# A graph layer: zero matmuls first, x loaded later, one selection moved, and smaller last output chunks

**Trace summary.** How to read it: one execution, slowest core, us unless ns; L and a number is a source line. 1 busy time by engine, 2 the same in 40 slices (tenths; PEclk the granted TensorE clock), 3 DMA queues, 4 the chain that set the end, 5 groups by cost and what they waited for, 6 DMA issues and landing times.

```text
span 650.7 us, 25442 instructions
## 1 busy us (share of the span) xinstructions
PE 624.6 (96%) x10256; PEld 381.9 (59%) x10256; DVE 518.8 (80%) x914; ACT 588.2 (90%) x691; POOL 432.0 (66%) x425
## 2 busy tenths in 40 slices
PE   5998999999999999999999999999999999998991
PEld 4854565555555555565556555555555555555671
DVE  5438888888888888888888888888888888886785
ACT  3357999999999999999999999999999999994564
POOL 3057777777777777777777777777777777772000
PEclk9998999999999999999999999999999999999997
DMA  8695453444444443434344444444343434331022
GB/s 256 251 292 168 117 166 116 129 117 127 129 118 129 116 134 114 129 117 133 113 131 117 130 115 127 124 127 129 113 133 117 129 114 133 115 99 34 25 91 86
DMA packets 40767, 83.92 MB, mean 129 GB/s; under 512 B 8228, under 2 KB 19647, under 8 KB 40743
## 3 DMA queue, kind: packets, MB, share of 16 engines
q0 software_dynamic: 19968, 54.55, 28.1%
q1 hardware_dynamic: 20775, 29.07, 14.6%
HBM read 77.11 MB, written 6.48 MB: 128 GB/s over the span
## 4 chain that ended last, share of the span: by engine, by line
POOL 65%; issue 20%; PE 8%; DMA 2%; DVE 2%; ACT 1%; SPq 1%; POOLq 0%; ACTq 0%; DVEq 0%
POOL msg L332 65%; PE psum L498 3%; PE psum L548 3%; PE psum L679 2%; DMA xT_sb<-in_xT 1%; DMA msg<-h_table,src_sb 1%; DVE stats L972 0%; DVE a L911 0%; DVE z L967 0%; DMA h_table<-h_sb 0%; ACT z L461 0%; PE psum L521 0%; DVE msg L805 0%; ACT e L439 0%; POOLq L75 0%
## 5 line engine op out<-in xcount | busy, mean ns | idle before, releaser
L332 POOL DMA_INDIRECT msg<-h_table,src_sb x416 | 425.6, 1023 | 157.4 <-issue 126.4
L536 PE MATMUL psum<-m_sb,a 128*32 128x256 f32 x6656 | 380.0, 380 | 0.6 <-DVE a L774 0.5
L536 PEld LDWEIGHTS psum<-m_sb,a 128*32 128x32 f32 x6656 | 211.3, 111 | 125.9 <-issue 2.5
L797 DVE SCALAR_TENSOR_TENSOR e<-e,psum 128x1024 f32<-128x1024 f32 (+1 forms) x105 | 127.2, 1211 | 84.9 <-ACT e L377 84.8
L805 DVE TENSOR_TENSOR msg<-e,msg 128x1024 f32<-128x1024 f32 (+1 forms) x105 | 127.0, 1209 | 6.2 <-DMA msg<-h_table,src_sb 6.0
L774 DVE SCALAR_TENSOR_TENSOR a<-e,psum 128x1024 f32<-128x1024 f32 x104 | 126.3, 1214 | 0.7 <-issue 0.7
L521 PE MATMUL psum<-att,m_sb 64*128 64x256 f32 x832 | 117.8, 402 | 3.0 <-DMA att<-in_attrT 3.0
L377 ACT ACTIVATE e<-e,half_one 128x1024 f32<-128x1024 f32 (+1 forms) x105 | 118.7, 1131 | 0.0
L357 ACT ACTIVATE e<-e,half_one 128x1024 f32<-128x1024 f32 x104 | 118.5, 1140 | 0.1
L352 ACT ACTIVATE e<-psum 128x1024 f32<-128x1024 f32 x104 | 106.4, 1023 | 11.2 <-PE psum L521 11.2
L370 ACT ACTIVATE psum<-m_bias 128x1024 f32<-128x1024 f32 x104 | 106.9, 1028 | 10.6 <-PE psum L505 7.7
(11 more groups left out here) (71 smaller groups left out, 232.3 us busy)
## 6 DMA issues: line engine op xcount, KB each, us to landing
att<-in_attrT SPq DMA_DIRECT2D x52, 256.0 KB
msg<-h_table,src_sb POOLq DMA_INDIRECT x416
z<-in_x SPq DMA_DIRECT2D x1, 3200.0 KB, 15.3
h_table<-h_sb SPq DMA_DIRECT2D x12, 256.0 KB, 3.3
out<-z SPq DMA_DIRECT2D x5, 512.0 KB
xT_sb<-in_xT SPq DMA_DIRECT2D x1, 1152.0 KB, 10.4
xT_sb<-in_xT SPq DMA_DIRECT2D x2, 512.0 KB, 6.3
xT_sb<-in_xT SPq DMA_DIRECT2D x1, 1024.0 KB, 8.0
```

What stands on the lines that cost most here:

```text
L332: pool.indirect_dma_start(msg[:, g % 4, j * F:(j + 1) * F], None, h1_table, bass.IndirectOffsetOnAxis(src_sb[:, t:t + 1], 0))\
L536: last = nc.tensor.matmul(u2[b][c:c + TWIN, h, j * F:(j + 1) * F], a1[:, b, e0 + c:e0 + c + TWIN], m2_sb[:, kf, :], start=False, stop=(kf ...
L797: nc.vector.scalar_tensor_tensor(out=e, in0=e, scalar=LN_MAX, in1=u2_part(b, half), op0=ALU.min, op1=ALU.max).then_inc(wf_ready, 1)
```

**Starting point.**

| | before |
|---|---|
| median of 3 runs (lowest to highest) | 654.51 us (652.38 to 655.49) |
| the profiled execution's own time; its span | 652.47 us; 650.7 us |
| busy: TensorE, ScalarE, VectorE, GpSimd | 96%, 90%, 80%, 66% |
| load of `x` into `z`, issued at 35.51 us | 3,200 KB, 15.3 us to landing |
| DMA moved 30 to 40, 40 to 50, 50 to 60 us | 205, 359, 147 GB/s |
| granted TensorE clock 40 to 50, 50 to 60 us | 1.00, 0.83 |

**Task.**

```python
h1 = h @ aw_W + aw_b
C = 0.5 * (jnp.cos(edge_weight * (PI / CUTOFF)) + 1.0)
Wf = ssp(ssp(edge_attr @ m1_W + m1_b) @ m2_W + m2_b)   # ssp(x) = softplus(x) - log 2
Wf = Wf * C[:, None]
msg = h1[src] * Wf
agg = jax.ops.segment_sum(msg, dst, num_segments=n_nodes)
out = ssp(agg @ o1_W + o1_b) @ o2_W + o2_b
...
x = _layernorm(x + out, axis=-1)
```

**Modification.** It has five parts. Nine matmuls of zeros run on TensorE before its first real one, and the zeros are written first on VectorE. The first piece of `xT` is halved. The load of `x` is issued after the attributes of the fourth round of groups (3 of 26, counted from 0) and not right after the `h1` table; the addition of `o2`'s bias to it is done two tiles at a time in the second half of the group loop, which is split in two on VectorE. The last group's selection is built between its first half filter and its message. Stage three has 8 chunks of 3, 4, 4, 4, 4, 3, 2 and 1 tiles, and the last two are normalized after all sums.

```diff
-        XT_CUTS = [0, 512, 1024, 2048, NP]
+        XT_CUTS = [0, 256, 512, 1024, 2048, NP]
...
+        SIZES = [3, 4, 4, 4, 4, 3, 2, 1]
...
@@ SyncE
-            for i in range(4):
+            for i in range(5):
...
-            sp.dma_start(z[:, :, :], x.rearrange("(t p) f -> p t f", p=P)).then_inc(x_loaded, 16)
-
             def attributes(q, k):
...
             sp.dma_start(o2_sb[:, :, :], o2_W.rearrange("(k p) f -> p k f", p=P)).then_inc(o_loaded, 16)
+            sp.dma_start(z[:, :, :], x.rearrange("(t p) f -> p t f", p=P)).then_inc(x_loaded, 16)
             with sp.Fori(4, NG // UNROLL) as q:
@@ TensorE
+            pe.wait_ge(zeros_ready, 1)
+            for _ in range(9):
+                nc.tensor.matmul(psum[:, 0, :], zeros_bf[:, 0:P], zeros_bf[:, :], start=True, stop=True)
             pe.wait_ge(aw_loaded, 16)
@@ VectorE
+            nc.vector.memset(zeros_bf[:, :], 0.0).then_inc(zeros_ready, 1)
             nc.vector.memset(m1_sb[:, :], -LN2).then_inc(m1_filled, 1)
...
-                if fits and edge and s == NG - 1:
-                    match_own(s, k)
-                    place_own(s, k)
-                    weigh_own(s, k)
...
-                for half in range(2):
-                    filt(g, k, half)
-                    message(g, k, g // UNROLL, half)
+                filt(g, k, 0)
+                if fits:
+                    match_own(g, k)
+                    place_own(g, k)
+                    weigh_own(g, k)
+                message(g, k, g // UNROLL, 0)
+                filt(g, k, 1)
+                message(g, k, g // UNROLL, 1)
...
-                with dve.Fori(1, NG // UNROLL - 1) as q:
+                pairs = NG // UNROLL - 1 - NTILES // 2
+                with dve.Fori(1, pairs) as q:
                     for k in range(UNROLL):
                         step(q * UNROLL + k, k, fits, q)
-                    residual(q - 1)
-                residual(NTILES - 1)
+                with dve.Fori(pairs, NG // UNROLL - 1) as q:
+                    for k in range(UNROLL):
+                        step(q * UNROLL + k, k, fits, q)
+                    residual((q - pairs) * 2, 2)
+                if NTILES % 2:
+                    residual(NTILES - 1, 1)
```

More of the change, by code:

```diff
@@ L71, in gnn_resnorm_kernel @@
     H1_BEFORE_M1 = 8
-    CHUNKS = (NTILES + TILES - 1) // TILES
-    assert KF == 2 and NG % UNROLL == 0 and NG // UNROLL - 1 == NTILES and N + WIN <= NP + WIN and NWIN * WIN == NP
+    CHUNKS = 8
+    assert KF == 2 and NG % UNROLL == 0 and NG // UNROLL - 2 > NTILES // 2 and N + WIN <= NP + WIN and NWIN * WIN == NP
     with ExitStack() as ctx:
@@ L163, in gnn_resnorm_kernel @@
         o_loaded = sem("o_loaded")
-        XT_CUTS = [0, 512, 1024, 2048, NP]
-        xT_loaded = [sem(f"xT_loaded{i}") for i in range(4)]
+        XT_CUTS = [0, 256, 512, 1024, 2048, NP]
+        xT_loaded = [sem(f"xT_loaded{i}") for i in range(5)]
         x_loaded = sem("x_loaded")
@@ L170, in gnn_resnorm_kernel @@
         m1_filled = sem("m1_filled")
+        zeros_ready = sem("zeros_ready")
         m2_bias_ready = sem("m2_bias_ready")
@@ L224, in gnn_resnorm_kernel @@
         block = ctx.enter_context(nc.Block())
-        rest = NTILES - TILES * (CHUNKS - 2)
+        SIZES = [3, 4, 4, 4, 4, 3, 2, 1]
+        assert sum(SIZES) == NTILES
         def first_tile(c):
-            return 0 if c == 0 else (rest + 1) // 2 + TILES * (c - 1)
+            return sum(SIZES[:c])
         def chunk_tiles(c):
-            return (rest + 1) // 2 if c == 0 else rest // 2 if c == CHUNKS - 1 else TILES
+            return SIZES[c]
         EARLY = P * first_tile(2)
@@ L255, in _ @@
             xT_v = xT.rearrange("(k p) n -> p k n", p=P)
-            for i in range(4):
+            for i in range(5):
                 a, b = XT_CUTS[i], XT_CUTS[i + 1]
                 sp.dma_start(xT_sb[:, :, a:b], xT_v[:, :, a:b]).then_inc(xT_loaded[i], 16)
-                if i == 0:
+                if i == 1:
                     sp.dma_start(dst_g[:, :], dst_groups).then_inc(dst_loaded, 16)
@@ L267, in _ @@
                     sp.dma_start(o1_bias[:, :], o1_b).then_inc(bias_loaded, 16)
-                if i == 1:
+                if i == 2:
                     sp.wait_ge(m1_filled, 1)
@@ L467, in outputs @@
                 act.wait_ge(bias_loaded, 64)
-                for c in range(CHUNKS + 2):
-                    if c < CHUNKS:
-                        o_exp(c)
+                for c in range(CHUNKS):
+                    o_exp(c)
                     if c >= 2:
                         o_rstd(c - 2)
-                    if c < CHUNKS:
-                        o_ln(c)
+                    o_ln(c)
                     if c >= 2:
                         o_norm(c - 2)
+                for c in (CHUNKS - 2, CHUNKS - 1):
+                    o_rstd(c)
+                for c in (CHUNKS - 2, CHUNKS - 1):
+                    o_norm(c)
             with act.If(widest_span < WIN):
@@ L717, in _ @@
             nc.vector.memset(half_one[:, :], 0.5)
-            nc.vector.memset(zeros_bf[:, :], 0.0)
             dve.wait_ge(dst_loaded, 16)
@@ L841, in add_own, with residual @@
                 add_window(sums, start, agg_added)
-            def residual(t):
+            def residual(t, n):
                 dve.wait_ge(x_loaded, 16)
-                nc.vector.tensor_tensor(z[:, bass.ds(t, 1), :], z[:, bass.ds(t, 1), :], o2_bias[:, :].unsqueeze(1),
-                                        ALU.add).then_inc(xb_ready, 1)
+                nc.vector.tensor_tensor(z[:, bass.ds(t, n), :], z[:, bass.ds(t, n), :],
+                                        o2_bias[:, :].unsqueeze(1).to_broadcast([P, n, F]), ALU.add).then_inc(xb_ready, n)
             def add_all(g, k):
@@ L992, in outputs @@
                 steps[0] = 0
-                for c in range(CHUNKS + 2):
-                    if c < CHUNKS and (c > 0 or not early):
+                for c in range(CHUNKS):
+                    if c > 0 or not early:
                         o_clamp(c)
@@ L1001, in outputs @@
                         dve.wait_ge(xb_ready, NTILES)
-                    if 1 <= c <= CHUNKS:
+                    if c >= 1:
                         o_sum(c - 1)
+                o_sum(CHUNKS - 1)
+                for c in (CHUNKS - 2, CHUNKS - 1):
+                    o_scale(c)
             with dve.If(widest_span < WIN):
```

**Outcome.** About level: a run takes 0.44% more time than it did.

| | before | after |
|---|---|---|
| median (lowest to highest), 8 runs each | 653.96 us (650.74 to 655.49) | 655.68 us (654.99 to 657.84) |
| ratio to before, 95% interval | | 1.0044 (1.0025 to 1.0064) |
| profiled execution; its span | 652.47 us; 650.7 us | 655.65 us; 653.7 us |
| busy: TensorE, ScalarE, VectorE, GpSimd | 96%, 90%, 80%, 66% | 96%, 90%, 80%, 66% |
| granted TensorE clock 10 to 20, 50 to 60 us | 1.00, 0.83 | 0.66, 1.00 |

The kernel became slower, by 0.25 to 0.64%. The ratio is taken over all runs of both kernels; the two medians alone lie 0.26% apart. The 3.0 us between the two spans split at two marks: GpSimd's first gather and VectorE's message of the last group. The stretch up to the first gather is called the head here.

The account below looks back on a forecast made before the run. The prediction took TensorE to set the pace from about 65 us to the last groups, and VectorE and ScalarE to end the last stage. Sum: 654.5 - 4 + 0.7 - 0.3 = 650.9 us, range 648.0 to 654.3.

Parts of the forecast that it names:

- Neither the zeros nor the halved piece brings the head forward: Start of the `h1` table: it hangs on an `xT` piece landing at 13.65 us; nothing gained, TensorE's idle time may grow.
- the sentence on the other side: Strongest way to a slower kernel: `x` at 87 us loses 4.5 us again, head idle time costs 1.5 us: 656 us.
- TensorE sets the pace: Group loop from about 65 us to the last groups: TensorE's work is dense, 5.31 us a group; earlier losses stay lost.
- loading `x` later gives back 3 to 4.5 us: Groups 2 to 5: 4.55 us are lost while `x` lands; loading it later should remove most, 3 to 4.5 us.
- The load costs 0.5 to 1.5 us at its new place: Group loop near 87 us: the load may delay some gathers, with GpSimd running less far ahead; 0.5 to 1.5 us lost.
- The moved selection is hidden: Last group: its message waits 1.52 us for its gather, so the moved selection is hidden either way.
- The smaller last chunks give 0.3 us: Last stage, ended by VectorE and ScalarE: a one-tile last chunk is shorter but repeats fixed steps; about 0.3 us gained.

**Why the prediction was wrong.**

The main cause of the measured outcome is the head, the stretch up to GpSimd's first gather, and in it the nine zero matmuls. The changed kernel took 655.68 us against 653.96, a ratio of 1.0044 (1.0025 to 1.0064), and with the nine zero matmuls left out, all other parts kept, it took 653.28 us, 0.9996 (0.9984 to 1.0008) of the kernel before. The zeros warm TensorE, so the first sixteen `h1` passes take 3.91 us and not 5.25; but those were not what the head waited for. TensorE then idles 2.01 us, does 1.55 us of work and idles 1.94 us more; the granted clock is at 0.50 (1.2 GHz) from about 12.4 to 19.3 us, and the next 48 passes, on which the table and so the first gather hang, take 12.99 us and not 10.63. The first gather comes at 41.05 us and not at 38.13. With more zero matmuls in those two idle stretches the clock stayed at 1.00 and the 48 passes took 10.52 us, so idle time and not the added work lowered it; that kernel still took 655.02 us, since it lost 6.00 us more at the load's new place. The Trainium skill, TensorE: Matmul & The Clock Gate, Part 1, says that the slow clock is the default state and that activity releases it, and in HAM oscillation that waits for a DMA between bursts of matmuls bring it back; the trace agrees that a wait brings it back, with 0.50 after the first, though that one was for VectorE and not for a DMA.

Point by point:

- *Neither the zeros nor the halved piece brings the head forward, so nothing is gained there.* Nothing was gained, but this term failed too: it was put at 0, and the first gather came 2.92 us later. I saw that idle time before the `xT` piece may grow and gave it 1.5 us, only in the sentence on the other side; it belonged in the sum. The same trace already had the pattern: 3.00 us of idle time ahead of 51.85 us, then an `m2` of 5.28 us, not 3.64, at a granted clock of 0.83 over that stretch.
- *TensorE sets the pace, and what it loses early is lost for good; loading `x` later gives back 3 to 4.5 us.* This is the main step that failed: what TensorE lost early was not lost for good, and its gain didn't reach the end. TensorE did win 4.02 us by group 5, as much as forecast. The kernel did not: moved alone in the kernel before, the load changed the time to 652.75 us, 0.9988 (0.9973 to 1.0002), and with it put back in the changed kernel the ratio was 1.0045 (1.0030 to 1.0061) against 1.0044. The loop ends on GpSimd's gathers. In the kernel before, the last group's message already waits 1.52 us for its gather; the prediction read that row, but for the moved selection alone. Once its gathers had begun, GpSimd waited for no other engine in any of the eight kernels (no idle stretch between two of them is over 0.32 us), and from the start of the first to the end of the last they took 550.8 to 552.5 us on GpSimd, wherever the load stood. So part of TensorE's gain is paid at the new place, and what is left over is waited for at the end, for gathers: an early gain on one of two streams that end together is worth nothing. The profile page's chain of waits put 65% of the span on GpSimd's gathers; I read the busy share instead.
- *The load costs 0.5 to 1.5 us at its new place, near 87 us.* It was issued at 92.14 us and cost TensorE 2.23 us in the changed kernel. Without the zeros one distance between `m2` starts was 8.54 us and the next 6.31, 4.23 us lost; with zeros in the idle stretches too 10.32 and 6.30, 6.00 us lost. In these two TensorE's idle time there also lowered the clock to 0.50. With the load spread over 13 pieces the distance was 5.34 us: the burst beside the gathers is what costs, but without it the time was still 657.03 us, 1.0047 (1.0030 to 1.0064) of the kernel before.
- *The moved selection is hidden.* Right: it ends at 593.64 us in the changed kernel, and the message behind it still waits until 595.63 us for its gather.
- *The smaller last chunks give 0.3 us.* From the last group's message to the end the changed kernel took 58.07 us against 57.67, and three variants with the same chunks 58.38 to 58.49. The sign was wrong, by less than a microsecond; no run changed the chunks alone, so this is read from the traces only. Two kernels, one with each set of chunks, took longer here in their profiles (59.77 and 59.22 us) at a granted clock of 0.73 and 0.72 over 6 us near 600 us.

Why the gathers, without waiting for anyone, keep to TensorE's 5.31 us a group can be read from the traces too: a gather that starts within 1.0 us of VectorE's message multiplication ends 0.81 to 0.83 us after the multiplication does and so takes up to 2.00 us, not 0.95 (97 to 102 gathers in each kernel for its 105 multiplications; the two exceptions started within 0.02 us of it). So the gathers follow the messages' distance, and TensorE's pace reaches them that way, but a lead that TensorE wins does not. That the multiplication is the cause is read from the times; no run left it out or changed it alone. A later first gather (by 2.35 us, with a memset ahead of it) brought the last message later by as much in its profile, but TensorE's groups moved with it, and the median rose by 1.3 us only.

**What to carry to other kernels.**

Warming an engine's clock helps only if its next work is there when it is warm: here a faster start ended in idle time, the clock fell again, and the later and larger work paid. Before a stall is counted as gain, look for a second stream with the same period that ends at the same place (here GpSimd's gathers), and at who waits for whom at the end; a win on one alone is waited away. The large load that stalled the loop at one place stalled it at another; spread out it stalled it at neither.

**What the runs showed of the hardware that I had not expected.**

In the changed kernel the clock fell to 0.50 about 1.5 us after an idle stretch of 2.01 us, just before a second one of 1.94 us; without the zeros, with stretches of 1.03 and 0.91 us around the same work, it stayed at 1.00. The nine zero matmuls took 4.02 us, 0.45 us each, where two of the same shape at 27.26 us took 0.59 us together. The column of the granted clock reads 1.00 there, but the trace's first record of the clock starts at 5.60 us in the changed kernel and at 8.94 us in the kernel before; so the slow first microseconds show in durations alone.

In the steady loop one gather instruction of four takes 1.25 us and the others 0.95, and it is the one that starts 0.78 us after VectorE's message multiplication, in the kernel before and in the changed one alike. Where a gather starts sooner after the multiplication it takes longer, and ends at the same distance behind it (GpSimd's waits in the kernel before: us in total, times, longest; then a timeline of before; then two of after):

```profile
POOL msg L332 <- issue: 126.4, 415, 0.3
```

```profile
579.29 1.22 DVE L805 TENSOR_TENSOR msg<-e,msg 128x1024 f32<-128x1024 f32 x1
580.07 1.25 POOL L332 DMA_INDIRECT msg<-h_table,src_sb  x1 [0.30 <-issue]
581.63 0.95 POOL L332 DMA_INDIRECT msg<-h_table,src_sb  x1 [0.30 <-issue]
```

```profile
48.14 1.22 DVE L809 TENSOR_TENSOR msg<-e,msg 128x1024 f32<-128x1024 f32 x1
...
48.71 1.47 POOL L331 DMA_INDIRECT msg<-h_table,src_sb  x1 [0.30 <-issue]
...
53.80 1.23 DVE L809 TENSOR_TENSOR msg<-e,msg 128x1024 f32<-128x1024 f32 x1 [0.37 <-DMA msg<-h_table,src_sb]
...
54.24 1.61 POOL L331 DMA_INDIRECT msg<-h_table,src_sb  x1 [0.30 <-issue]
```

The three gathers started 0.78, 0.57 and 0.44 us after the multiplication, took 1.25, 1.47 and 1.61 us, and ended 0.81 to 0.82 us after its end. Ahead of the first message, at 48.66 us in the kernel before, seven gathers in a row took 0.94 or 0.95 us. Four gathers at 0.95 us with 0.30 us of issue each would be 5.0 us; with the long one they are 5.3, the loop's period. The two engines are thus tied to each other without a semaphore. The Trainium skill, SBUF — State Buffer, Who interferes with whom, says that a VectorE instruction with two inputs in SBUF contends with a GpSimd instruction that reads SBUF. The message multiplication has two such inputs, and the times above agree. The same section infers that such a multiplication leaves the descriptors of GpSimd's DMA alone; the longer gathers speak against that here, but no run took the multiplication away.
